# One block for the second attention and the second feed-forward: the norm reads the attention's result in PSUM, and the rank products start with the rows' high halves

## The chip, the cores and the metric

The kernel runs on the eight cores of one Trainium2 chip, one program on all of them. Each core has a matrix engine (TensorE, PE in the profile, with its weight loads as PEld), a vector engine (VectorE, DVE), a scalar engine (ScalarE, ACT), GpSimd (POOL) and SyncE (SP), which here only issues transfers. They run side by side, each its own list of instructions in order, and wait for each other by semaphores. The metric is the time on the device, in microseconds, of the slowest core. The cores do the same amount of work on different rows and don't exchange anything.

## The reference, cut to what matters

Two layers, each a cross attention and a feed-forward, all with a residual. The change lies between the last two lines: the end of the second attention and the first part of the second feed-forward, which mixes eight experts of low rank.

```python
x = x + _L0_xattn_ref(_layernorm(x), ctx, ctx, mask, ...)
x = x + _L0_ffn_ref(_layernorm(x), ...)
x = x + _L1_xattn_ref(_layernorm(x), ctx, ...)          # ends with: out @ wo
x = x + _L1_ffn_ref(_layernorm(x), ...)

def _L1_ffn_ref(x, ...):                                # E=8 experts, K=2 chosen, rank R=64, I=896
    conf = sigmoid(x @ conf_W.T + conf_b)
    top_bids, sel = top_k(conf * expert_wealth, K)
    routing = softmax(top_bids)
    base_g, base_u = x @ base_gate, x @ base_up
    for e in range(E):
        g = base_g + x @ gate_A[e] @ gate_B[e] * SCALING
        u = base_u + x @ up_A[e] @ up_B[e] * SCALING
        h = silu(g) * u
        oe = h @ base_down + h @ down_A[e] @ down_B[e] * SCALING
        out = out + sum(routing * (sel == e))[..., None] * oe
```

## The kernel before, in words

A core has 128 rows of 256 numbers in the second layer's feed-forward. There is no scheduler: the order of every engine's instructions is the order in which the functions write them, and every wait is written out. Each stage is a block (`nc.Block()`): at the end of one all engines meet at a barrier and branch to their part of the next. PSUM has eight banks of 128x512 numbers of 4 bytes. Matrices are multiplied as pairs of bf16 halves: a value is split in a high half (rounded to bf16) and a low half (the rest), and `TERMS = ((0, 0), (0, 1), (1, 0))` are the three products of halves that are summed.

`second_attention` ends with `output_heads` (L1305): the heads' products with `WO` are summed in bank 7, on top of the residual. Then the vector engine copies bank 7 to `XO` in SBUF (L1183), and the block ends.

`second_ffn` is the next block. In order of time:

- The norm: `bn_stats` of `XO` (L1475), `bn_aggr` (L1477), the root on the scalar engine (L1419), its inverse (L1479), and the normalised rows `xn` (L1480, named `xnD` in the trace). The scalar engine then brings in its table for Exp (L79, `bring_table`: a table load and a one-column activation).
- The matrix engine, in the meantime, does the `wealth` product (L1567) and six products of zeros (`keep_warm`, L85), which only keep it busy. It then turns the rows over (L1571, two transposes to one bank), starts the confidences with their bias (L1573) and does two more warm products.
- The vector engine copies the turned rows to `hf` (L1486), the scalar engine rounds them to the high halves in `hT` (L1422, `hTd` in the trace), and the vector engine makes the low halves (L1488).
- Confidences (L1577) from `hf`, then Exp (L1424), and on the vector engine 13 small operations (L1492 to L1502) that find the two best experts of each row and leave the choice in `RT`.
- Meanwhile the rank products `ranks_up` (L1586): 24 matmuls each for gate and up, all three terms of one 128-column tile after the other. Their results are rounded (`z`, L1432, L1508).
- `RT` is turned over (L1604), then come base(0) (12 matmuls, L1597, tile 0 of the shared gate and up products), the eight products that spread the choice over the ranks (`pick`, L1610), their copy `MK` (L1440), and the masked ranks `zm` (L1513, four operations). base(1) to base(3) are issued behind the picks.
- `experts(m)` (L1639): 24 matmuls for each of seven tiles of the hidden width. Behind experts(0) stands `shares` (L1620, base(4), L1625), the weights of the two chosen experts, then base(5) and base(6), then experts(1), and on through the down projections `down` (L1648) and `gather` (L1654) to the end.

`BASE_BANKS` says in which PSUM bank each base(m) is summed, and `lora(m, w)` gives the bank of `experts(m)`: 2 and 3 for even m, 4 and 5 for odd m.

Of the kernel before, what the change touches and what calls it, by code (L numbers as in the profile page):

```python
# [8 lines left out]
ALU = mybir.AluOpType  # L9
# [3 lines left out]
P = 128  # L13
# [896 lines left out]
def second_attention(p):  # L910
# [3 lines left out]
    with ExitStack() as c:  # L914
# [19 lines left out]
            p.sems(c, "var6 sd6 xn6 dch6 tr6 hhi6 hlo6 tab6 kp6 ksq6 kms6 krms6 kinv6 kdiag6 krep6 krot6 kt6 ktlo6 v6 vout6 vlo6 lo6 "  # L934
                      "qp6 qsq6 qss6 qrms6 rq6 qt6 qtlo6 xq6 late6 s6 nb6 e6 sum6 on6 oT6 kT6 phi6 plo6 pv6 ohi6 olo6 y6")
        UPD = [(x, w, k) for x, w in TERMS for k in range(KD)]
# [17 lines left out]
        with nc.Block() as block:  # L954
            @block.sync
            def _(sp):
                load_weights(p, sp, "WB WD WDA WDB")

            @block.gpsimd
            def _(g):  # L960
                for cc in range(2):
                    g.wait_ge(s_kt, cc + 1)
                    split_in_place(g, p.KT[:, 2 * cc:2 * cc + 2, T1:T1 + S, :]).then_inc(s_ktlo, 1)
                def queries(u):
                    g.wait_ge(s_qt, u + 1)
                    split_in_place(g, QT[:, REP1 * u:REP1 * u + REP1, :, :]).then_inc(s_qtlo, 1)

                def turn_queries(u):
                    late = Chain(g, s_late, 3 * (u - 2))
                    g.wait_ge(s_xq, u - 1)  # L970
                    for i, table in enumerate((CQ, SQ2)):
                        late.add(g.tensor_tensor(four(QX[:, u - 2, i, :]), four(QX[:, u - 2, i, :]), over(table, 4), ALU.mult))
                    late.wait()
                    late.link(g.tensor_tensor(words_f32(QT[:, REP1 * u:REP1 * u + REP1, :, :]), four(QX[:, u - 2, 0, :]), four(QX[:, u - 2, 1, :]), ALU.add))
                    split_in_place(g, QT[:, REP1 * u:REP1 * u + REP1, :, :]).then_inc(s_qtlo, 1)

                queries(0)
                queries(1)
                g.wait_ge(s_tab, 5)
                turn_queries(2)  # L980
                turn_queries(3)
                split_late(p, g, slice(0, None))

            @block.scalar
            def _(act):
                norm_roots(p, act, s_var, s_sd)
                act.wait_ge(s_tr, 1)
                act.activation(hT[:, 0, :, :], bank[0][:, :].rearrange("p (k n) -> p k n", k=KD), ACT.Copy).then_inc(s_hhi, 1)
                for cc in range(2):
                    act.wait_ge(s_kp, cc + 1)  # L990
                    act.activation(sq[:, cc, :], bank[2 + cc][:, :], ACT.Square).then_inc(s_ksq, 1)

                def squares(u):
                    act.wait_ge(s_qp, u + 1)
                    act.activation(room[:, (2 + u) % 4, :], Qb(u)[:, :], ACT.Square).then_inc(s_qsq, 1)

                squares(0)
                act.wait_ge(s_kms, 1)
                act.activation(p.krms[:, 0, :], bank[0][:, 0:2 * KV1], ACT.Sqrt, bias=p.eps[:, 2:3]).then_inc(s_krms, 1)
                for u in range(1, KV1):  # L1000
                    squares(u)
                    if u >= 2:
                        act.activation(QX[:, u - 2, 0, :], Qb(u)[:, :], ACT.Copy)
# [15 lines left out]
                def high(u, k):  # L1019
                    i = NKT * u + k  # L1020
                    act.wait_ge(s_kT, i + 1)
                    if i >= 4:
                        act.wait_ge(s_pv, i - 3)
# [745 lines left out]
```

## Time and profile before

| | |
|---|---|
| time, median of 3 runs (lowest to highest) | 211.12 us (210.71 to 211.37) |
| profiled execution: its own time | 212.25 us |
| its span on the slowest core, core 1 (all cores 205.4 to 210.5) | 210.5 us |
| PE busy | 185.3 us, 88% of the span, 1518 matmuls |
| DVE busy | 141.5 us, 67% |
| ACT busy | 95.7 us, 45% |
| POOL busy | 91.2 us, 43%, nothing after 157.2 us |
| second attention ends, on core 1 | 159.8 us |
| second feed-forward | 160.6 us to the end |

The profiled execution is one run of the program; its span goes from the first to the last instruction of the slowest core, and its own time holds 1.75 us more, around the span. All times below are microseconds from the start of core 1's span. A view by time merges like instructions into one line. The end of a matmul is modelled, so matmuls of one line follow each other at a shorter pitch than the length of one: six warm products take 1.47 us, though one is shown with 0.38 us.

### The profile page before, as it was taken

Reading aid. Unit: us, or ns where it says so; the run is one execution under the profiler, and the core shown is the slowest. Engines: PE = TensorE matmul, PEld = TensorE weight load, DVE = VectorE, ACT = ScalarE, POOL = GpSimd, SP = SyncE. Lnnn points to the kernel's source line nnn. Section 1 sums busy time; section 2 is a strip of 40 time slices with the busy share of each in tenths; the row PEclk is TensorE's granted clock in tenths of the full one; section 3 lists DMA queues with packets and bytes.
Section 4 is the critical chain, followed back from the end, with each engine's and each line's share of the span. In section 5 each row is a group of like instructions: output and inputs, shape, how many; then the busy total and the mean of one; then the engine's idle time right before and its main releaser. Section 6 shows DMA issues by size and latency. Waiting matters only on the chain. (4 is left out here: it accounts for less than half of the span.)

```text
span 210.5 us, 3884 instructions; the slowest of 8 cores (205.4 to 210.5 us)
## 1 busy us (share of the span) xinstructions
PE 185.3 (88%) x1518; PEld 132.6 (63%) x1518; DVE 141.5 (67%) x316; ACT 95.7 (45%) x195; POOL 91.2 (43%) x105
## 2 busy tenths in 40 slices
PE   7069889999799979677899988999998999999994
PEld 2038665764547643337885466677875889888872
DVE  6266589685694779754998657758464761856663
ACT  3010359985535541512438656564626374322310
POOL 8995338797000300300058999999980000000000
PEclk9855899999999999859999999999999999999999
DMA  5899999960000000039999000000000000000000
GB/s 149 246 306 330 338 265 328 317 242 15 2 3 0 0 0 0 3 103 288 298 310 315 12 3 0 3 0 0 3 0 2 3 3 0 0 3 2 3 0 25
DMA packets 11608, 20.61 MB, mean 98 GB/s; under 512 B 1732, under 2 KB 7494, under 8 KB 11334
## 3 DMA queue, kind: packets, MB, share of 16 engines
q1 hardware_dynamic: 10374, 19.48, 29.5%
q10 hardware_dynamic: 928, 0.79, 1.3%
q0 software_dynamic: 288, 0.10, 0.4%
q8 instruction: 12, 0.20, 0.4%
q14 instruction: 6, 0.05, 0.1%
HBM read 20.33 MB, written 0.13 MB: 97 GB/s over the span
## 5 line engine op out<-in xcount | busy, mean ns | idle before, releaser
L826 POOL TENSOR_TENSOR kv_room<-kv_room 128x512 bf16<-128x512 f32 x6 | 6.6, 1118 | 52.2 <-POOLq L271 19.4
L463 DVE TENSOR_REDUCE NM<-pair 128x2 bf16<-128x512 f32 (+1 forms) x24 | 15.8, 688 | 5.8 <-PE pair L578 3.8
L1639 PE MATMUL d<-zm,WB 128*128 128x256 bf16 x168 | 19.3, 273 | 0.3 <-DVE zm L1513 0.3
L1639 PEld LDWEIGHTS d<-zm,WB 128*128 128x128 bf16 x168 | 16.3, 98 | 2.3 <-issue 0.5
L1016 ACT ACTIVATE E<-c,bias,rq 128x512 f32<-128x512 f32 x16 | 12.3, 774 | 4.9 <-DVE bias L1108 4.9
L1117 DVE TENSOR_TENSOR ropeT<-c,ropeT 128x512 bf16<-128x512 f32 x16 | 10.7, 685 | 5.6 <-ACT ropeT L1024 5.6
L826 POOL TENSOR_TENSOR WB<-WB 128x448 bf16<-128x448 f32 x16 | 14.3, 937 | 0.0
L1024 ACT ACTIVATE ropeT<-c 128x512 bf16<-128x512 f32 x16 | 9.2, 599 | 9.4 <-PE c L1260 9.4
L1248 PE MATMUL c<-kv_room,QT 128*128 128x512 bf16 x48 | 13.0, 387 | 0.1
L79 ACT ACT_TABLE_LOAD x8 | 10.3, 1283 | 3.6 <-issue 3.4
L1273 PE MATMUL c<-kv_room,ropeT 128*128 128x128 bf16 x144 | 10.1, 218 | 1.3 <-DVE ropeT L1117 1.2
L1273 PEld LDWEIGHTS c<-kv_room,ropeT 128*128 128x128 bf16 x144 | 8.9, 96 | 2.8 <-DVE ropeT L1117 1.8
L85 PE MATMUL pair<-warm 128*128 128x512 bf16 x31 | 9.4, 452 | 1.3 <-POOL warm L294 1.3
L1103 DVE TENSOR_REDUCE nm<-c 128x1 f32<-128x512 f32 x16 | 10.5, 680 | 0.1
L1654 PE MATMUL d<-WQ,WDA 128*128 128x256 bf16 x84 | 10.3, 272 | 0.0
L1260 PE MATMUL c<-identf,E 128*128 128x128 f32 x64 | 9.1, 273 | 0.0
L388 ACT ACTIVATE kv_room<-pair 128x512 f32<-128x512 f32 x15 | 8.0, 620 | 2.5 <-PE pair L602 2.5
L826 POOL TENSOR_TENSOR WQ<-WQ 128x4096 bf16<-128x4096 f32 x1 | 7.0, 7016 | 4.4 <-DMA WQ<-WQ_in 4.4
L1654 PEld LDWEIGHTS d<-WQ,WDA 128*128 128x128 bf16 x84 | 8.2, 97 | 1.0
L476 DVE CAST Qt<-pair 2x512 bf16<-2x512 f32 x8 | 5.6, 697 | 3.9 <-PE pair L592 3.8
L367 ACT ACTIVATE Qt<-pair,cols 99x512 bf16<-99x512 f32 x8 | 5.6, 708 | 5.4 <-PE pair L534 5.4
L580 PE MATMUL pair<-Km,Qt 99*128 99x512 bf16 x16 | 6.1, 380 | 1.7 <-DVE NM L463 1.7
(308 smaller groups left out, 480.5 us busy)
## 6 DMA issues: line engine op xcount, KB each, us to landing
WB<-WB_in SPq DMA_DIRECT2D x1, 3584.0 KB, 16.2
WQ<-WQ_in SPq DMA_DIRECT2D x1, 2048.0 KB, 16.1
WO<-WO_in SPq DMA_DIRECT2D x1, 2048.0 KB, 19.7
WG<-WG_in SPq DMA_DIRECT2D x1, 1792.0 KB, 15.2
WDA<-WDA_in SPq DMA_DIRECT2D x1, 1792.0 KB, 24.5
raw<-w12T_in SPq DMA_DIRECT2D x1, 1408.0 KB, 15.3
WA<-WA_in SPq DMA_DIRECT2D x1, 1024.0 KB, 22.5
WD<-WD_in SPq DMA_DIRECT2D x1, 896.0 KB, 19.6
```

The costliest lines, as they stand in the source:

```text
L79: act.activation(p.idle[:, :], p.eps[:, 0:1], function)
L85: pe.matmul(out, p.warm[:, 0:P], p.warm[:, :], start=True, stop=True)
L463: v.tensor_reduce(out, src, AX.X, ALU.max, negate=True).then_inc(s_fa, 1)
L826: return g.tensor_tensor(half(words, 1), words_f32(words), half(words, 0), ALU.subtract)
L1016: act.activation(E[:, u % 2, h, :], Sb(h)[:, :], ACT.Exp, bias=bias[:, u % 2, h:h + 1], scale=rq[:, 1, REP1 * u + h:REP1 * u + h + 1], acc ...
L1024: act.activation(PTs[:, i % 4, 0, :], turned(u, k)[:, :], ACT.Copy).then_inc(s_phi, 1)
L1103: ch.add(v.tensor_reduce(nm[:, u % 2, h:h + 1], Sb(h)[:, :], AX.X, ALU.max, negate=True))
L1117: v.tensor_tensor(PTs[:, i % 4, 1, :], turned(u, k)[:, :], PTs[:, i % 4, 0, :], ALU.subtract).then_inc(s_plo, 1)
L1248: pe.matmul(Sb(h)[:, :], half(QT[:, REP1 * u + h, :, :], x), half(p.KT[:, u, :, :], y), start=(i == 0), stop=False)
L1273: mm = pe.matmul(bank[6][:, h * P:(h + 1) * P], PTs[:, i % 4, x, h * P:(h + 1) * P], half(p.V[:, k, u * HD1:(u + 1) * HD1, :], y), start=( ...
L1639: mm = pe.matmul(lora(m, w), half(p.WB[:, w, t, m * P:(m + 1) * P, :], x), zm[:, y, w, t, :], start=(i == 0), stop=(i == 3 * ET1 - 1))
L1654: mm = pe.matmul(ranks(t), half(p.WDA[:, m, t * P:(t + 1) * P, :], x), HW[:, y, m, :], start=(m == 0 and i == 0), stop=(m == MT1 - 1 and i ...
```

## The change

The two functions get one block between them, so that there is no barrier and only one branch between the attention and the feed-forward. The attention's copy of bank 7 to `XO` is gone: `bn_stats` waits for the attention's last matmul and reads bank 7, as the normalisation does, and the scalar engine copies bank 7 to `XO` once `xn` is there. The six warm products ahead of the transposes become eight, in bank 2. The two transposes go to two banks (`across`). The scalar engine takes the high halves straight from PSUM, one bank at a time, while the vector engine copies the other bank to `hf`; the table for Exp comes after both. The matrix engine starts with the terms of `ranks_up(0)` that need only high halves, 16 matmuls; then come the confidences, the eight matmuls with low halves, and `ranks_up(1)` in the same manner. Its accumulation is started once per bank. base(4) moves from `shares` to behind base(3) and from bank 6 to bank 5, base(5) and base(6) to banks 6 and 7.

Of the diff the lines are shown that differ in more than their indentation; the semaphores' names and the line numbers of loops are cut.

```diff
-def second_attention(p):
+def second_attention(p, block):
...
+        p.attended, p.s_attended = bank[7][:, 0:D], s_y
...
-        with nc.Block() as block:
...
                 attended_pair(0)
                 attended_pair(1)
-                v.wait_ge(s_y, 1)
-                v.tensor_copy(p.XO[:, :], bank[7][:, 0:D]).then_inc(s_dch, 1)
...
-def second_ffn(p):
+def second_ffn(p, block):
...
+        across = [bank[1][:, 0:P], bank[6][:, 0:P]]
...
-        BASE_BANKS = (6, 7, 1, 4, 6, 7, 6)
+        BASE_BANKS = (6, 7, 1, 4, 5, 6, 7)
...
-        with nc.Block() as block:
...
                 act.activation(ls[:, 0:1], mv[:, 1:2], ACT.Sqrt, bias=p.eps[:, 0:1]).then_inc(s_sd, 1)
-                bring_table(p, act, ACT.Exp)
+            act.wait_ge(s_xn, 1)
+            act.activation(p.XO[:, :], p.attended, ACT.Copy).then_inc(s_kept, 1)
+            act.wait_ge(s_tr, 1)
+            act.activation(hT[:, 0, 0, :], across[0], ACT.Copy).then_inc(s_hhi, 1)
                 act.wait_ge(s_hf, 1)
-                act.activation(hT[:, 0, :, :], hf[:, :, :], ACT.Copy).then_inc(s_hhi, 1)
+            act.activation(hT[:, 0, 1, :], across[1], ACT.Copy).then_inc(s_hhi, 1)
+            bring_table(p, act, ACT.Exp)
...
-                v.bn_stats(st[:, :], p.XO[:, :]).then_inc(s_st, 1)
+            v.wait_ge(p.s_attended, 1)
+            v.bn_stats(st[:, :], p.attended).then_inc(s_st, 1)
...
-                v.tensor_scalar(xn[:, :], p.XO[:, :], mv[:, 0:1], ls[:, 1:2], ALU.subtract, ALU.mult).then_inc(s_xn, 1)
+            v.tensor_scalar(xn[:, :], p.attended, mv[:, 0:1], ls[:, 1:2], ALU.subtract, ALU.mult).then_inc(s_xn, 1)
...
-                v.tensor_copy(hf[:, :, :], bank[1][:, 0:KD * P].rearrange("p (k n) -> p k n", k=KD)).then_inc(s_hf, 1)
+            v.tensor_copy(hf[:, 1, :], across[1]).then_inc(s_hf, 1)
                 v.wait_ge(s_hhi, 1)
+            v.tensor_copy(hf[:, 0, :], across[0]).then_inc(s_hf, 1)
+            v.wait_ge(s_hhi, 2)
+            v.wait_ge(s_hf, 2)
...
-                keep_warm(p, pe, bank[7][:, :], 6)
+            keep_warm(p, pe, bank[2][:, :], 8)
...
-                keep_warm(p, pe, bank[7][:, :], 2)
-                pe.wait_ge(s_hf, 1)
-                for k in range(KD):
-                    mm = pe.matmul(bank[0][:, E1:2 * E1], hf[:, k, :], p.confT[:, k, :], start=False, stop=(k == KD - 1))
-                mm.then_inc(s_lg, 1)
-                keep_warm(p, pe, bank[7][:, :], 1)
+            keep_warm(p, pe, bank[2][:, :], 2)
                 pe.wait_ge(p.split_done, p.HAVE["WA"])
-                pe.wait_ge(s_hlo, 1)
+            pe.wait_ge(s_hhi, 2)
...
-                def ranks_up(w):
+            def ranks_up(w, terms, first):
                     for t in range(ET1):
-                        for i, (x, y, k) in enumerate([(x, y, k) for x, y in TERMS for k in range(KD)]):
-                            mm = pe.matmul(bank[4 + w][:, t * P:(t + 1) * P], half(p.WA[:, k, w, t * P:(t + 1) * P, :], x), hT[:, y, k, :], start=(i == 0), stop=(i == 5))
-                    mm.then_inc(s_zp, 1)
+                    for x, y in terms:
+                        for k in range(KD):
+                            mm = pe.matmul(bank[4 + w][:, t * P:(t + 1) * P], half(p.WA[:, k, w, t * P:(t + 1) * P, :], x), hT[:, y, k, :],
+                                           start=(first and t == 0 and (x, k) == (0, 0)), stop=(not first and t == ET1 - 1 and k == KD - 1))
+                return mm
...
-                ranks_up(0)
-                ranks_up(1)
+            high_first = ((0, 0), (1, 0))
+            ranks_up(0, high_first, True)
+            pe.wait_ge(s_hf, 2)
+            for k in range(KD):
+                mm = pe.matmul(bank[0][:, E1:2 * E1], hf[:, k, :], p.confT[:, k, :], start=False, stop=(k == KD - 1))
+            mm.then_inc(s_lg, 1)
+            pe.wait_ge(s_hlo, 1)
+            ranks_up(0, ((0, 1),), False).then_inc(s_zp, 1)
+            ranks_up(1, high_first, True)
+            ranks_up(1, ((0, 1),), False).then_inc(s_zp, 1)
...
                 base(3)
+            pe.wait_ge(s_zlo, 2)
+            base(4)
...
                     pe.transpose(bank[0][0:2, 0:P], share[:, :], p.identf[:, :]).then_inc(s_shT, 1)
-                    base(4)
                     pe.wait_ge(s_bev, 3)
...
-                        if m == 1 and w == 0:
-                            pe.wait_ge(s_bev, 4)
+                    if m == 1:
+                        pe.wait_ge(s_bev, 4 + w)
...
-        second_attention(p)
-        second_ffn(p)
+        with nc.Block() as block:
+            second_attention(p, block)
+            second_ffn(p, block)
```

The order on the matrix engine, from the attention's last products to the first of base(0). In brackets stands what an instruction waits for: xn9 is `s_xn`, hf9 `s_hf`, hlo9 `s_hlo`, hhi9 `s_hhi`. Before:

```order
L1564 UNCONDITIONAL_BRANCH [waits barrier_Pool_Activation_PE_DVE_SP_release]
L1567 MATMUL d<-wealth,ones 128x8 [waits in_conf]
L85 MATMUL d<-warm 128x512 x6
L1571 MATMUL d<-identf,xnD 128x128 [waits xn9]
L1571 MATMUL d<-identf,xnD 128x128
L1573 MATMUL d<-confb,ones 128x8
L85 MATMUL d<-warm 128x512 x2
L1577 MATMUL d<-confT,hf 128x8 [waits hf9]
L1577 MATMUL d<-confT,hf 128x8
L85 MATMUL d<-warm 128x512
L1586 MATMUL d<-hTd,WA 128x128 [waits hlo9,split_done]
L1586 MATMUL d<-hTd,WA 128x128 x47
```

The same place on the same engine after the change:

```order
L1573 MATMUL d<-wealth,ones 128x8 [waits in_conf]
L85 MATMUL d<-warm 128x512 x8
L1577 MATMUL d<-identf,xnD 128x128 [waits xn9]
L1577 MATMUL d<-identf,xnD 128x128
L1579 MATMUL d<-confb,ones 128x8
L85 MATMUL d<-warm 128x512 x2
L1588 MATMUL d<-hTd,WA 128x128 [waits hhi9,split_done]
L1588 MATMUL d<-hTd,WA 128x128 x15
L1609 MATMUL d<-confT,hf 128x8 [waits hf9]
L1609 MATMUL d<-confT,hf 128x8
L1588 MATMUL d<-hTd,WA 128x128 [waits hlo9]
L1588 MATMUL d<-hTd,WA 128x128 x31
```

Of two branches with a barrier between them one branch without a wait is left, just ahead of the first row shown. Two warm products have come ahead of the transposes and one has gone behind the confidences, and the confidences stand behind 16 of the 48 rank products instead of ahead of all.

The order on the scalar engine from the end of the attention to Exp (`conf`). Before:

```order
L954 UNCONDITIONAL_BRANCH
L1416 UNCONDITIONAL_BRANCH [waits barrier_Pool_Activation_PE_DVE_SP_release]
L1419 ACTIVATE lsD<-mvD,eps 128x1 [waits var9]
L79 ACT_TABLE_LOAD
L79 ACTIVATE idle<-eps 128x1
L1422 ACTIVATE hTd<-hf 128x256 [waits hf9]
L1424 ACTIVATE conf<-d 128x8 [waits lg9]
```

After:

```order
L1414 UNCONDITIONAL_BRANCH
L1417 ACTIVATE lsD<-mvD,eps 128x1 [waits var9]
L1419 ACTIVATE XO<-c 128x256 [waits xn9]
L1421 ACTIVATE hTd<-d 128x128 [waits tr9]
L1423 ACTIVATE hTd<-d 128x128 [waits hf9]
L79 ACT_TABLE_LOAD
L79 ACTIVATE idle<-eps 128x1
L1426 ACTIVATE conf<-d 128x8 [waits lg9]
```

The table load has moved from ahead of the high halves to behind them, and the copy of the attention's result has come in.

## Rows read from the trace of the kernel before

**Rows 1.** Chain that ended last, core 1, feed-forward: start, length, what.
```profile
164.24 2.84 PE d L1586 x48
167.09 0.27 PE d L1604
...
171.02 2.78 PE d L1639 x24
...
176.67 5.24 PE d L1639 x48
```

**Rows 2.** View by time: start, length, engine, line, operation, idle before it.
```profile
157.62 2.20 PE L1305 MATMUL c<-WO,room 128*128 128x256 bf16 x18
...
159.86 0.42 DVE L1183 COPY XO<-c 128x256 f32<-128x256 f32 x1 [1.20 <-PE c L1305]
...
160.61 0.43 DVE L1475 BATCH_NORM_STATS2 stD<-XO 128x6 f32<-128x256 f32 x1 [0.32 <-PEq L954]
160.61 0.35 PE L1567 MATMUL d<-wealth,ones 1*128 1x8 f32 x2 [0.79 <-PEq L954]
...
160.90 1.47 PE L85 MATMUL d<-warm 128*128 128x512 bf16 x6
...
161.60 1.28 ACT L79 ACT_TABLE_LOAD   x1
...
161.82 0.41 DVE L1480 TENSOR_SCALAR xnD<-XO,mvD,lsD 128x256 f32<-128x256 f32 x1
...
162.28 0.44 PE L1571 MATMUL d<-identf,xnD 128*128 128x128 f32 x2
```

**Rows 3.** View by time, from the turned rows to Exp.
```profile
162.76 0.42 DVE L1486 COPY hf<-d 128x256 f32<-128x256 f32 x1 [0.31 <-PE d L1571]
162.90 0.20 ACT L79 ACTIVATE idle<-eps 128x1 f32<-128x1 f32 x1
...
162.97 0.60 PE L85 MATMUL d<-warm 128*128 128x512 bf16 x2
...
163.24 0.59 PEld L1577 LDWEIGHTS d<-confT,hf 128*128 128x128 f32 x4 [0.16 <-DVE hf L1486]
...
163.67 0.43 DVE L1488 TENSOR_TENSOR hTd<-hf,hTd 128x256 bf16<-128x256 f32 x1 [0.48 <-ACT hTd L1422]
...
163.95 0.18 ACT L1424 ACTIVATE conf<-d 128x8 f32<-128x8 f32 x1 [0.32 <-PE d L1577]
```

**Rows 4.** View by time, from the choice of experts to the masked ranks.
```profile
166.66 0.23 DVE L1500 TENSOR_SCALAR RT<-order,best 128x8 f32<-128x8 f32 x1
...
167.12 0.60 ACT L1432 ACTIVATE z<-d 128x512 bf16<-128x512 f32 x1 [0.74 <-PE d L1586]
...
167.61 0.25 ACT L1437 ACTIVATE RTb<-d 16x128 bf16<-16x128 f32 x1
...
167.97 0.61 PE L1610 MATMUL d<-RTb,pick 16*128 16x128 bf16 x8
...
168.51 2.19 PE L1597 MATMUL d<-hTd,WG 128*128 128x128 bf16 x36
169.58 2.50 DVE L1513 TENSOR_TENSOR zm<-z,MK 128x1024 bf16<-128x1024 bf16 x4 [1.15 <-ACT MK L1440]
```

**Rows 5.** View by time, the shares behind experts(0).
```profile
173.64 0.27 PE L1620 MATMUL d<-identf,share 128*2 128x128 f32 x1
...
173.95 0.27 ACT L1449 ACTIVATE shareT<-d 2x128 f32<-2x128 f32 x1 [1.77 <-PE d L1620]
174.51 0.71 PE L1625 MATMUL d<-shareT,pickw 2*128 2x128 f32 x4
```

**Rows 6.** Stretches of PE: length, busy, granted clock, DMA share, GB/s.
```profile
5.30:10.40 5.10, 0.05 (x1) 0.86 0.88 244
10.40:22.50 12.10, 10.13 (x34) 0.50 1.02 323
```

**Rows 7.** View by time, an idle stretch at full clock.
```profile
75.70 0.40 PE L785 MATMUL pair<-identb,hq 128*128 128x128 bf16 x4 [0.73 <-DVE hq L746]
```

More of the change, by code:

```diff
@@ L1365, in second_ffn, with _, queries, turn_queries @@
-def second_ffn(p):
+        @block.sync
+        def _(sp):
+            load_weights(p, sp, "WB WD WDA WDB")
+        @block.gpsimd
+        def _(g):
+            for cc in range(2):
+                g.wait_ge(s_kt, cc + 1)
+                split_in_place(g, p.KT[:, 2 * cc:2 * cc + 2, T1:T1 + S, :]).then_inc(s_ktlo, 1)
+            def queries(u):
+                g.wait_ge(s_qt, u + 1)
+                split_in_place(g, QT[:, REP1 * u:REP1 * u + REP1, :, :]).then_inc(s_qtlo, 1)
+            def turn_queries(u):
+                late = Chain(g, s_late, 3 * (u - 2))
+                g.wait_ge(s_xq, u - 1)
+                for i, table in enumerate((CQ, SQ2)):
+                    late.add(g.tensor_tensor(four(QX[:, u - 2, i, :]), four(QX[:, u - 2, i, :]), over(table, 4), ALU.mult))
+                late.wait()
+                late.link(g.tensor_tensor(words_f32(QT[:, REP1 * u:REP1 * u + REP1, :, :]), four(QX[:, u - 2, 0, :]), four(QX[:, u - 2, 1, :]), ALU.add))
+                split_in_place(g, QT[:, REP1 * u:REP1 * u + REP1, :, :]).then_inc(s_qtlo, 1)
+            queries(0)
+            queries(1)
+            g.wait_ge(s_tab, 5)
+            turn_queries(2)
+            turn_queries(3)
+            split_late(p, g, slice(0, None))
@@ L1396, in second_ffn @@
         bank = [p.ps(f"d{i}", [P, 512], c) for i in range(8)]
[L1397 removed]
+        across = [bank[1][:, 0:P], bank[6][:, 0:P]]
+        (s_kept, s_st, s_var, s_sd, s_xn, s_dch, s_tr, s_hf, s_hhi, s_hlo, s_lg, s_wl, s_wt, s_conf, s_diff, s_ex, s_rt, s_rtT, s_rtc, s_sh, s_shT, s_shc, s_zp, s_zhi, s_zlo,
          s_mkp, s_mk, s_wp, s_wrep, s_zm, s_bs, s_bev, s_lo, s_gl, s_ul, s_sil, s_hw, s_hs, s_hwhi, s_hshi, s_hwlo, s_hslo,
          s_yp, s_ys, s_yhi, s_ylo, s_y, s_x) = \
[L1400 removed]
+            p.sems(c, "kept9 st9 var9 sd9 xn9 dch9 tr9 hf9 hhi9 hlo9 lg9 wl9 wt9 conf9 diff9 ex9 rt9 rtT9 rtc9 sh9 shT9 shc9 zp9 zhi9 zlo9 mkp9 mk9 wp9 wrep9 zm9 "
                       "bs9 bev9 lo9 gl9 ul9 sil9 hw9 hs9 hwhi9 hshi9 hwlo9 hslo9 yp9 ys9 yhi9 ylo9 y9 x9")
```

1170 lines of the change are left out of this document (573 added, 597 removed).

## The prediction

> **What bounds the kernel now.** I read four views of core 1. First the chain of waits that ended last: from the start of the second feed-forward it stands on TensorE nearly throughout, with MK and zm as the only long pieces elsewhere ahead of the experts [rows 1]. From experts(1) on TensorE works without a gap up to the last down projection, so what moves the start of experts(1) moves the end by as much. Then the view by time around the change. It shows that two strings run side by side from the last output product (ends 157.62 + 2.20 = 159.82) to that place.
>
> The matrix string: transposes at 162.28, 48 rank products from 164.24, the turning of RT at 167.09, the picks at 167.97, base(1) to base(3) from 168.51, experts(0) at 171.02 [rows 1, 2, 4]. The routing string: confidences, Exp at 163.95, small VectorE operations one after another, RT finished at 166.66 + 0.23 = 166.89 [rows 3, 4]. The rank products' modelled end is 164.24 + 2.84 = 167.08 and the turning of RT starts at 167.09, only 0.20 us after RT was done. Both strings arrive at that instruction within 0.2 us of each other. So a gain on the rank products alone is worth at most that, and any delay of Exp is paid in full. This is the reading on which everything below rests: the question is when Exp starts, not when the rank products start.
>
> **Ahead of the transposes.** Removed are the copy to XO (0.42) and the barrier with a branch (0.32 of idle on VectorE), together 160.61 - 159.86 = 0.75 us from the last product to bn_stats [rows 2]. The statistics now start at about 159.86, and if their steps keep their lengths xn is done at 162.23 - 0.75 = 161.48 and the transposes could start at 161.53. Reading PSUM instead of SBUF I cost at nothing: the normalisation of 256 columns from SBUF took 0.41, the copy of 256 columns from PSUM 0.42 [rows 2]. The Trainium skill (VectorE: DVE Perf Modes, "Why PSUM operands drop a tier") says that an fp32 operand in PSUM keeps VectorE at its plain rate while one in SBUF may go at twice that. By it xn would be some 0.1 us later; the two rows, equal within 0.01, don't bear that out here.
>
> But TensorE doesn't wait for xn alone, it has warm products ahead. Two products take 0.60 and six 1.47, so one more costs 0.87/4 = 0.218 [rows 2, 3]. The wealth product starts 0.29 before the first of them. Eight and the wealth product need 0.29 + 8 x 0.218 = 2.03 us. The wealth product can't start much before the modelled end of the output products: at the earliest 159.70 (one pitch, 2.20/18 = 0.12, before the end), at the latest 160.05, if the whole 0.32 that VectorE sat at the barrier is the branch's and falls on TensorE. I take 159.76, nearer to no bubble, as a queue can hold the branch behind matmuls still at work. The transposes then start at 161.79 (bounds 161.73 and 162.08), 0.49 earlier than before, and the warm products, not xn, set it. The copy of the attention's result on ScalarE runs from 161.52 to about 161.94, while the transposes run: nothing, as the turned rows come only 0.48 after the transposes' start [rows 2, 3]. If the warm products weren't there, that copy would end just at the turned rows.
>
> **From the transposes to Exp.** Call the transposes' start T. On ScalarE: the turned rows can be read at T + 0.48, as VectorE did (162.28 to 162.76) [rows 2, 3]. Two roundings of 128 columns follow. The nearest row from PSUM is 0.27 for 128 columns [rows 5]; from above it is the 0.42 that VectorE takes for 256 [rows 3]. With 0.27 each and 0.04 between them they end at T + 1.06. Only now comes the table for Exp, 1.28, and its one-column activation, 0.20 [rows 2, 3]: Exp can start at T + 2.60. Before, this load ran from 161.60 to 162.88, behind the norm's root and beside xn and the transposes: its cover is what the change takes away. On TensorE: the first rank product comes 0.14 after the rounding it waits for, as before (163.67 + 0.43 = 164.10 to 164.24), so at T + 1.20; the two warm products are out of the way by then. A rank or base product costs (2.84 - 2.19)/12 = 0.054 [rows 1, 4], so 16 take 0.87 to T + 2.07. From the load of the confidences' weights to Exp is 163.95 - 163.24 = 0.71 [rows 3]: Exp at T + 2.78, or some hundredths less, as a weight load may run ahead. I take T + 2.75 = 164.54. Before it was 163.95. Exp is later by 0.59; bounds: T = 161.53 and ScalarE alone, +0.18; T = 162.08 with 2.80 and 0.1 longer roundings each, +1.1.
>
> The Trainium skill (ScalarE: Activation LUTs, "What ACT_TABLE_LOAD costs") gives the load 1283 ns, as the row does, and a drain of about 1380 ns with it. By that the Exp would be later by a further 1.4. In the row the one-column activation starts at 162.90, 0.02 after the load's 1.28 is over, so no such wait is seen; it stays as a small rival.
>
> **From Exp to experts(1).** RT and its turning move with Exp: 167.09 + 0.59 = 167.68. The rank products are issued by T + 1.20 + 48 x 0.054 + 0.34 for the confidences (an estimate, half of 0.71) = 165.9, modelled end 0.2 later: 1.0 us earlier than before, and TensorE then stands idle for some 1.7 us. That is where the gain of the high halves goes. A small one is left: ScalarE's second z (167.12 + 0.60) held up the copy RTb, whose turned row was there at 167.36, to 167.61 [rows 4]; now z is long done. base(0) fills most of that time on TensorE, so I count 0.10. The picks start at 167.97 + 0.59 - 0.10 = 168.46, base(1) at 169.00, and with base(4) four tiles are issued: 2.19 + 0.65 = 2.84, modelled end 171.84, next product about 0.16 before that, 171.68. The masked ranks: 169.58 + 0.49 + 1.25 (two of four) = 171.32, and 0.19 later, as before, 171.51. experts(0) therefore starts at 171.68 behind base(4), 0.66 later than 171.02.
>
> Behind experts(0) base(4) is missing (-0.65), and what it covered shows: the share's turning, its copy, the products. Before, 173.64 to 174.51 = 0.87 lay between them; the bare string is 0.31 + 0.27 and about 0.06 = 0.64 [rows 5]. Gain 0.23. experts(1) starts 0.66 - 0.23 = 0.43 later. Its second half now waits for base(4)'s copy, 0.4 us of ScalarE work that is done during base(5) and base(6).
>
> **Sum.** +0.43: 212.25 + 0.43 = 212.68 for the profiled execution, 1.13 above the median runs; on their median 211.12 + 0.43 = 211.55. With the bounds of Exp's delay +0.02 to +0.94, so 211.1 to 212.1. A difference under 0.3% (0.63 us, 210.49 to 211.75) is about what a measurement of this kernel can't tell from no change.
>
> **Rivals.**
> *The head start passes* (18%): Exp isn't late, by something the rows don't show, and TensorE goes from the rank products straight to RT at about 166.2. Then experts(0) starts at 171.68 - 167.68 + 166.2 = 170.2, 0.8 earlier, and with the shares' 0.23 the end is 1.0 earlier: 210.1. For it: the rank products were as late as RT before. Against it: it needs RT 0.8 us earlier than before, and neither the table load nor the 16 products ahead of the confidences can be hidden.
> *The branch and the warm products hold the transposes* (25%), the slower side: TensorE pays the branch after the output products in full and starts the wealth product and its eight fillers at 160.05. T = 162.08, Exp +0.93 (with 2.80), end +0.77: 211.9, and 212.1 with longer roundings. It decides from T = 162.0 on, where +0.63 is passed. For it: TensorE waited 0.79 at that place, more than VectorE's copy and sum can explain to the hundredth. Against it: the branch now waits for nobody.
> *A longer table switch* (5%): one more 1.28 ahead of Exp would make +0.43 + 1.28 = +1.7, 212.8. The activation right behind the load speaks against it.
> *The clock falls in the new idle stretch* (4%). The granted clock was at 0.50 (1.2 GHz) for 12.1 us after TensorE had idled for 5 us [rows 6], while 0.73 us of idle at 75.0 left it at full [rows 7]; 1.7 us lies between. Twelve microseconds at 0.50 would cost up to 6: 217.5.
>
> **Chances.** My case has 48%. The 80% range goes from 210.5 to 212.3: it leaves out most of the first rival and the last two. The first gives faster 0.17 (a part of it ends within 0.3%), mine and the weaker half of the second same 0.50, the rest slower 0.33.
>
> **What would show it.** bn_stats at 0.04 after the last output product; transposes between 161.7 and 162.1 right behind a warm product; roundings near 0.27; the table load directly behind the second and Exp about 2.75 after the transposes; TensorE idle for 1 to 2 us ahead of the turning of RT; experts(0) behind base(4) rather than behind zm; share to its products 0.6. I am wrong if Exp starts earlier than 164.0, if no idle stands ahead of RT's turning, or if the part before 159.8 changes.

## The result: slower by 0.9%, and where the time went

The changed kernel takes 212.55 us (median of 7 runs, 211.00 to 213.04) against 211.20 us for the kernel before in the same comparison. The ratio is 1.0087, 95% interval 1.0045 to 1.0128, so 0.9 to 2.7 us more. Any kernel here runs now and then in a slower state; the ratios leave such runs out and the medians don't, so the two need not agree. In a second comparison (e5 below) the ratio was 1.0146 (1.0100 to 1.0193). I had forecast 211.55 us and no difference that can be measured; the time lies outside the range of 210.5 to 212.3.

| | before | after |
|---|---|---|
| time, median | 211.12 us (3 runs), 211.20 (7 runs) | 212.55 us |
| profiled execution: its own time, its span | 212.25, 210.5 us | 212.52, 210.7 us |
| PE busy | 185.3 us, 88% | 186.9 us, 89% |
| DVE, ACT busy | 141.5, 95.7 us | 139.9, 96.3 us |

The spans of two single executions say little here, since the part up to the attention's end, which is the same work in both kernels, ended anywhere between 153.9 and 159.8 us on the sixteen profiled cores. So I compare a stretch that begins behind it: from the modelled end of the attention's last output product to the first product of the shares (L1625 before, L1639 after), the work the change touches. Behind it, the rest of the span is 35.9 to 36.0 us on every core of both kernels.

| start, us behind the last output product | before, 8 cores | after, 3 cores | after, 5 cores |
|---|---|---|---|
| bn_stats | 0.78 to 0.79 | 0.04 | 0.04 |
| transposes | 2.46 | 1.98 | 1.98 |
| first rank product | 4.41 | 3.15 | 3.15 |
| Exp of the confidences | 4.13 | 4.64 | 4.64 |
| RT's turning | 7.27 | 7.78 | 7.78 |
| experts(0) | 11.20 | 11.89 | 13.52 |
| first product of the shares | 14.69 | 15.23 | 16.86 |

Two losses show: 0.54 us on all cores, and 1.63 us more on five of the eight. The view by time of core 5, one of the five, after the change:

```profile
157.91 0.43 DVE L1478 BATCH_NORM_STATS2 stD<-c 128x6 f32<-128x256 f32 x1 [1.20 <-PE c L1303]
...
159.12 0.54 DVE L1483 TENSOR_SCALAR xnD<-c,mvD,lsD 128x256 f32<-128x256 f32 x1
...
159.86 0.38 PE L1577 MATMUL d<-identf,xnD 128*128 128x128 f32 x2
...
160.28 0.28 ACT L1421 ACTIVATE hTd<-d 128x128 bf16<-128x128 f32 x1 [0.19 <-PE d L1577]
...
160.60 0.28 ACT L1423 ACTIVATE hTd<-d 128x128 bf16<-128x128 f32 x1
160.90 1.28 ACT L79 ACT_TABLE_LOAD   x1
...
161.02 1.05 PE L1588 MATMUL d<-hTd,WA 128*128 128x128 bf16 x16
...
161.91 0.56 PE L1609 MATMUL d<-confT,hf 128*128 128x8 f32 x4
...
162.33 1.95 PE L1588 MATMUL d<-hTd,WA 128*128 128x128 bf16 x32
162.51 0.18 ACT L1426 ACTIVATE conf<-d 128x8 f32<-128x8 f32 x1
...
165.22 0.23 DVE L1506 TENSOR_SCALAR RT<-order,best 128x8 f32<-128x8 f32 x1
...
165.65 0.27 PE L1617 MATMUL d<-identf,RT 128*16 128x128 f32 x1 [1.37 <-DVEq L1510]
...
167.07 4.48 PE L1602 MATMUL d<-hTd,WG 128*128 128x128 bf16 x48
...
171.39 2.78 PE L1653 MATMUL d<-zm,WB 128*128 128x256 bf16 x24
```

The rank products start early, at 161.02 (1.26 us earlier than before, counted from the last output product). But the confidences stand in their middle, at 161.91, Exp comes at 162.51, and TensorE then waits 1.37 us for RT. The line to look at is the one before the last: 48 base products take 4.48 us, where 36 took 2.19 [rows 4]. At the pace of the 36 they should take 2.84, and on core 0, whose clock held, they took 2.85. The granted clock tells why. Stretches of TensorE on core 5, and the answering ones of core 0, where nothing fell (length, busy, granted clock, DMA share, GB/s):

```profile
161.00:164.20 3.20, 3.20 (x53) 1.00 0.03 5
164.20:165.65 1.45, 0.08 (x2) 1.00 0.00 0
165.65:167.40 1.75, 1.75 (x27) 1.00 0.00 0
167.40:170.90 3.50, 3.50 (x38) 0.51 0.00 0
170.90:174.00 3.10, 3.10 (x35) 1.00 0.02 5
```

```profile
161.90:163.30 1.40, 0.07 (x2) 1.00 0.00 0
163.30:165.10 1.80, 1.76 (x27) 1.00 0.00 0
165.10:168.60 3.50, 3.50 (x56) 1.00 0.00 0
```

The same program, the same idle stretch, and 38 products in 3.5 us at 0.51 (1.2 GHz) on one core against 56 at 1.00 (2.4 GHz) on the other. The clock was still full for about 1.8 us of work behind the idle and fell only then. Core 5 is also the slowest core of that execution, at 210.7 us; core 0 ended at 206.8. Of these 3.9 us only 1.63 are the fall; the rest lies ahead of the attention's end, 157.9 us on core 5 and 155.6 on core 0.

### The profile page after: what moved, and what is told of

It is laid out like the page before. It is cut to its first block, busy times and chain, and to the rows that moved or that the text cites. A ratio compares the mean times of both kernels' runs of the same rounds, so it can differ in the third digit from the quotient of the medians.

```text
span 210.7 us, 3879 instructions; the slowest of 8 cores (206.8 to 210.7 us)
## 1 busy us (share of the span) xinstructions
PE 186.9 (89%) x1519; PEld 134.4 (64%) x1519; DVE 139.9 (66%) x316; ACT 96.3 (46%) x197; POOL 91.2 (43%) x105
## 4 chain that ended last, share of the span: by engine, by line
PE 38%; DVE 10%; ACT 7%; issue 2%; DVEq 0%
PE d L1653 9%; PE d L1668 4%; PE c L1271 3%; PE d L1602 3%; ACT E L1016 3%; PE c L1303 3%; PE c L1246 2%; DVE ropeT L1117 2%; PE c L85 1%; PE c L1258 1%; PE d L1662 1%; PE d L85 1%; ACT ropeT L1024 1%; PE c L1225 1%; PE c L1290 1%
## 5 line engine op out<-in xcount | busy, mean ns | idle before, releaser
L826 POOL TENSOR_TENSOR WO<-WO 128x4096 bf16<-128x4096 f32 x1 | 7.0, 7017 | 3.3 <-DMA WO<-WO_in 3.3
```

The lines of the kernel that those rows point to most:

```text
L826: return g.tensor_tensor(half(words, 1), words_f32(words), half(words, 0), ALU.subtract)
```

## The experiments

Theory A: Exp's delay is the 0.54, and the idle that it leaves on TensorE lets the clock fall, the 1.63. The rivals were another cause of the fall, a norm that pays for reading PSUM what it saves, and TensorE's own work as the bound. All sixteen kernels but e7, e9, e10 and e16 start from the changed kernel; these four start from the one before. "Stretch" is the one above, read on each of the eight cores of the profiled execution. e7 to e16 ran only once or twice, so they are compared by their traces and not by their times.

| | stretch, us | cores with the clock at 0.50 in it | idle ahead of RT's turning | Exp |
|---|---|---|---|---|
| before | 14.69 | 0 of 8 | none | 4.13 |
| after | 15.23 or 16.86 | 5 of 8 | 1.37 | 4.64 |
| e5 the same again | 15.23 or 16.86 | 4 of 8 | 1.37 | 4.64 |
| e1 six fillers | 15.23 | 0 | filled | 4.64 |
| e8 three fillers | 15.23 | 0 | about 0.7 | 4.64 |
| e11 one filler | 15.23 | 0 | 1.16 | 4.64 |
| e3 bases first | 15.05 | 0 | filled | 4.64 |
| e12 base(4) back | 15.20 or 16.34 | 5 | 1.37 | 4.64 |
| e15 table early | 15.24 or 16.85 | 5 | 1.37 | 4.64 |
| e2 first part alone | 14.07 | 0 | none | 3.52 |
| e4 confidences ahead | 14.22 | 0 | filled | 3.79 |
| e6 both, mended | 13.93 | 0 | filled | 3.52 |
| e13 confidences ahead, idle | 15.20 | 0 | 1.30 | 3.79 |
| e14 first part, idle | 15.52 or 16.6 | 2 | 1.45 | 3.52 |
| e7 before, idle | 15.92 | 0 | 1.25 | 4.13 |
| e9 before, idle | 16.13 | 0 | 1.46 | 4.13 |
| e10 before, idle | 16.53 or 17.67 | 1 | 1.87 | 4.13 |
| e16 before, idle | 17.17 or 18.3 to 19.8 | 7 | 2.48 | 4.13 |

Which cores fall is not left open by the traces, and the counts out of eight must be read with it. On each core all changes of the granted clock, over the whole span, lie whole multiples of one length apart (within 0.002 us), so each core has its own series of such instants, and against the program the series stands differently on every core. Carried on through the stretch, it sorts the changed kernel, e5, e12 and e15 without an exception: on the 19 cores with an instant 1.44 to 1.92 us behind RT's turning the clock fell at that instant, and on the 13 others it didn't. The two ends are read off the falls themselves; what is sharp is that no core without a fall lies between them, the nearest being at 1.28 and 2.00. So a kernel tests the idle only on cores that have an instant there. The same bracket in the other runs:

| | idle, us | cores with an instant 1.44 to 1.92 us behind RT's turning | of them fell |
|---|---|---|---|
| e1, e3 | filled | 5 and 6 | 0 |
| e8 | about 0.7 | 5 | 0 |
| e11 | 1.16 | 2 | 0 |
| e7 | 1.25 | 0 | |
| e13 | 1.30 | 4 | 0 |
| after, e5, e12, e15 | 1.37 | 19 | 19 |
| e9 | 1.46 | 0 | |
| e14 | 1.45 | 1 | 1 |
| e10 | 1.87 | 1 | 1 |
| e16 | 2.48 | 1 | 1 |

Outside it the clock fell on one core of e14, at 1.38 us, and on six of e16, from 0.36 us ahead of RT's turning to 0.14 behind it.

### e1, e8, e11: the idle filled in the changed kernel

```diff
+            keep_warm(p, pe, bank[2][:, :], 6)      # e8: 3, e11: 1
             pe.wait_ge(s_conf, 1)
             pe.wait_ge(s_rt, 1)
```

> The changed kernel with six warm products of zeros (bank 2) put ahead of TensorE's wait for RT, nothing else. On each core I measure the stretch from the modelled end of the attention's last output product to the first product of the shares: before 14.69 us on all eight cores, changed 15.23 on three cores and 16.86 on the five whose granted clock fell to 0.50 behind the 1.4 us idle. Theory A (the idle ahead of RT lets the clock fall): six products of 0.22 fill 1.3 of the 1.4 us, the clock stays at 1.00 on every core in 160 to 172, and the stretch is 15.2 to 15.3 on all eight; the time is 1 to 1.6 us under the changed kernel's, about +0.5 us against before. Rival B (the clock falls for another reason, such as the rank products' density or the one missing barrier): some cores still show 0.50 and 16.9.

The view by time of e1, core 5, at the place:

```profile
161.49 1.95 PE L1588 MATMUL d<-hTd,WA 128*128 128x128 bf16 x32
163.27 1.46 PE L85 MATMUL d<-warm 128*128 128x512 bf16 x6
164.81 0.27 PE L1618 MATMUL d<-identf,RT 128*16 128x128 f32 x1
```

The stretch is 15.23 on all eight cores and the clock at 1.00: six products of zeros, which compute nothing, take away the whole second loss in the stretch and leave the first untouched. The time, though, missed: 212.26 us, ratio 1.0078 (1.0040 to 1.0116), not 1 us under the changed kernel. So the time of the slowest core doesn't confirm what the falls cost: with them gone the ratio is within the interval of the changed kernel's. The spans averaged over all eight cores and the compared runs follow the stretch better: against the kernel before they moved by +0.71 us in e1 (stretch +0.54), -0.69 in e2 (-0.62), +0.34 in e3 (+0.36), -0.34 in e4 (-0.47) and -0.64 in e6 (-0.76). What makes the slowest of the eight cores of e1 0.6 us later still, I can't name; its scatter comes from the part ahead of the attention's end.

> The changed kernel with three warm products ahead of the wait for RT: 0.65 us filled, 0.7 us idle left. Theory A says that it is the length of the idle that counts: fewer cores fall than the five of eight at 1.4 us, one or two or none; those that stay have 15.23. If five or more still fall, it is not the length.

> The changed kernel with one warm product ahead of the wait for RT, idle of about 1.15 us left. A1: none falls, as 1.15 is under the 1.25 at which none fell. A2: some may still fall. Stretch 15.23 where the clock holds.

None of eight fell in either, while 19 of 32 did with 1.37 us (with e5, e12 and e15). For e8 that is five tests, for e11 only two, as the table shows. (On cores 0 and 6 of e11 the filler's record is missing from the trace, and the idle reads 1.37 there.)

### e5: how often

> The changed kernel once more, on the same chip as the next ones, to count how often the clock falls and to have its cores' spans beside those of the kernel with six filler products. Theory A: per core the stretch is either 15.23 us (clock at 1.00 throughout) or 16.86 (about 3.4 us at 0.50 from 1 to 4 us behind the idle), and about half of the cores fall; the mean span over the eight cores is 0.54 + 0.6 x 1.63 = about +1.5 us against before, where the filler kernel had +0.7. Rival: all cores at 15.23 here would mean that the fall seen first was chance.

Four of eight fell. Ratio to before 1.0146 (1.0100 to 1.0193). The mean span over the cores was 208.47 us against 207.50, +0.97, less than the +1.5 I had expected from both losses; the slowest core, which decides, was 2.95 us later on the mean (212.68 against 209.73). With half of the cores falling, one of the late ones would nearly always be among them; only one of the compared executions left a trace, so this is argued and not shown.

### e2: the first part alone

```diff
-            act.wait_ge(s_xn, 1)
-            act.activation(p.XO[:, :], p.attended, ACT.Copy).then_inc(s_kept, 1)
-            act.wait_ge(s_tr, 1)
-            act.activation(hT[:, 0, 0, :], across[0], ACT.Copy).then_inc(s_hhi, 1)
+            act.activation(p.idle[:, 1:2], p.eps[:, 0:1], ACT.Exp)
             act.wait_ge(s_hf, 1)
-            act.activation(hT[:, 0, 1, :], across[1], ACT.Copy).then_inc(s_hhi, 1)
-            bring_table(p, act, ACT.Exp)
+            act.activation(hT[:, 0, :, :], hf[:, :, :], ACT.Copy).then_inc(s_hhi, 1)
+            act.activation(p.XO[:, :], p.attended, ACT.Copy).then_inc(s_kept, 1)
...
-            keep_warm(p, pe, bank[2][:, :], 8)
+            keep_warm(p, pe, bank[2][:, :], 6)
...
+            ranks_up(0)     # all three terms, behind the confidences, as before
+            ranks_up(1)
```

> Only the first part of the change: one block, no copy on VectorE, the norm reads bank 7, six warm products, the copy to XO on ScalarE behind the high halves. The table for Exp, the halves by way of hf in one bank, the confidences ahead of the rank products, all three terms of a tile together and base(4) in the shares are as before. Theory A (what made the changed kernel slower is Exp's delay and the idle it makes, both from the new order behind the transposes): this part is a gain of 0.5 to 0.65 us, stretch 14.0 to 14.2 on all cores, clock at 1.00. Rival B (reading PSUM in the norm, the branch or the lost barrier costs as much as it saves): stretch 14.6 or more.

As theory A expects: 14.07 on all cores, 0.62 under before, and a measured gain, 210.41 us, ratio 0.9952 (0.9916 to 0.9988). So the merged block and the norm in PSUM are good; all of the loss is in the order behind the transposes. Core 4 of e2 shows what this part pays: the normalisation from PSUM took 0.54 us against 0.41 from SBUF [rows 2], and now sets the transposes.

```profile
159.19 0.54 DVE L1480 TENSOR_SCALAR xnD<-c,mvD,lsD 128x256 f32<-128x256 f32 x1
...
159.79 0.44 PE L1571 MATMUL d<-identf,xnD 128*128 128x128 f32 x2
...
161.46 0.18 ACT L1423 ACTIVATE conf<-d 128x8 f32<-128x8 f32 x1
...
161.74 2.84 PE L1586 MATMUL d<-hTd,WA 128*128 128x128 bf16 x48
...
164.60 0.27 PE L1606 MATMUL d<-identf,RT 128*16 128x128 f32 x1
```

### e3: real work in the idle

```diff
+            base(0)
+            base(1)
             pe.wait_ge(s_conf, 1)
             pe.wait_ge(s_rt, 1)
             pe.transpose(bank[0][0:2 * E1, 0:P], RT[:, :], p.identf[:, :]).then_inc(s_rtT, 1)
-            base(0)
+            base(2)
```

> The changed kernel with base(0) and base(1), which need no RT, ahead of the wait for RT, and base(2) between RT's turning and the picks. Theory A: the same 1.4 us idle is filled by 24 real matmuls (1.3 us) instead of zeros, so the clock holds on all cores, and the four tiles behind the picks become two, so experts(0) waits for zm again instead of base(4): stretch 15.23 - 0.15 = 15.05 to 15.1, time about +0.4 us against before. If the clock falls anyway, 16.7 or more on some cores.

15.05 and no fall, as expected. The time was 211.77 us, ratio 1.0012 (0.9963 to 1.0062). e1, whose stretch is only 0.18 us longer and has no fall either, was at 1.0078, so differences of some tenths of a microsecond are not settled by the times. experts(0) starts 3.93 us behind RT's turning again, as before, instead of 4.11.

### e4, e15, e12: which part delays Exp

```diff
+            act.activation(p.idle[:, 1:2], p.eps[:, 0:1], ACT.Exp)     # e15: only this, and the copy to XO behind the halves
...
+            pe.wait_ge(s_hf, 2)                                       # e4: confidences ahead of the ranks,
+            for k in range(KD):                                       #     base(0) ahead of RT, base(1) behind
+                mm = pe.matmul(bank[0][:, E1:2 * E1], hf[:, k, :], p.confT[:, k, :], start=False, stop=(k == KD - 1))
             ranks_up(0, high_first, True)
```

> The changed kernel with the table for Exp right behind the norm's root, the copy to XO behind the high halves, the confidences ahead of all rank products, and base(0) ahead of the wait for RT, base(1) between RT's turning and the picks. Theory A (Exp's start sets the stretch): Exp starts 1.8 instead of 2.65 us after the transposes, RT is done 0.85 us earlier, TensorE comes to its turning about then, behind base(0); the stretch is 14.2 to 14.4, clock at 1.00, time 0.3 to 0.5 us under before. Rival B (the stretch is bound by TensorE's own work behind the transposes, not by Exp): stretch near 15.0.

> The changed kernel with the table for Exp right behind the norm's root and the copy to XO behind the high halves; the confidences stay behind 16 rank products. In the changed kernel the confidences were done 0.04 us ahead of Exp and the table 0.12, so with the table gone Exp is no more than 0.05 earlier (4.60 to 4.64; 4.7 if the roundings wait for the table) and the stretch stays at 15.23 or 16.86. If Exp came at 4.2 or earlier, the table alone would have set it. Idle as in the changed kernel, so by A2 and A3 alike about half of the cores fall.

The table alone changed nothing (4.64 in e15), as expected; with the confidences moved ahead as well Exp came at 3.79 and the stretch was 14.22. So with the table gone the confidences still hold Exp. The table would hold it nearly as long: on core 5 of the changed kernel ScalarE was busy with it until 162.39, 0.12 us before Exp. That both have to go rests on this row, as no run moved the confidences alone. The time of e4 was 210.66 us, ratio 0.9998 (0.9961 to 1.0035), where I had expected 0.3 to 0.5 us under before: the 0.47 us of the stretch don't show in the time. e15 also gives another count, 5 of 8 cores fallen.

> The changed kernel with base(4) back in the shares and its old banks, nothing else. By my sum the move made experts(0) later by 0.07 to 0.18 behind RT's turning and shortened the shares by 0.15 to 0.23, so it is worth about nothing: experts(0) 3.93 after RT's turning (4.11 changed), stretch 15.2 to 15.3 where the clock holds. The falls should be as many as in the changed kernel, 4 or 5 of 8, since the idle is the same.

At full clock base(4) is worth nothing in either place, 15.20 and 15.23. Where the clock fell (5 of 8), it cost 1.15 us here and 1.63 with base(4) ahead of experts(0): the move used up the 0.33 us in which TensorE otherwise waits for zm ahead of experts(0) (core 0 of e12), and that is most of the difference.

### e7, e9, e10, e16: the idle alone, in the kernel before

```diff
                     else:
+                        for _ in range(6):      # e9: 7, e10: 9, e16: 12
+                            ch.link(v.tensor_scalar(eq[:, :], conf[:, :], 1.0, None, ALU.add))
                         v.sem_inc(s_rt, 1)
```

> The kernel before with six small linked VectorE operations (128x8) put between the finished RT and its semaphore, so that TensorE stands idle ahead of RT's turning for about 1.2 to 1.4 us; nothing of the change is in it. Theory A (an idle of that length behind the rank products lets the clock fall on some cores, whatever made it): some of the eight cores show 0.50 for some 3.4 us and 1.6 us more than the others. Rival B (the fall needs something else of the change): all eight cores at 1.00, stretch 14.69 + 1.2 = 15.9.

No core fell at 1.25 us, where I had expected some to. By the table above this is no test of theory A: no core of e7 has an instant 1.44 to 1.92 us behind RT's turning.

> The kernel before with seven small linked VectorE operations ahead of RT's semaphore: TensorE idle for about 1.45 us, just over the changed kernel's 1.37. With six (1.25 us of idle) no core fell. Theory A1 (the length of the idle decides and the border lies between 1.25 and 1.37): some cores fall, stretch 16.1 or 17.7. Theory A2 (it is not the length alone, the changed kernel's confidences in the middle of the rank products count too): none falls, stretch 16.1 on all.

> The same with nine operations: idle of about 1.87 us in the kernel before. By A1 most cores fall (more than the half of the changed kernel); by A2 they may fall here and not with seven; if none falls at 1.87 either, the idle ahead of RT isn't what lets the clock fall in the changed kernel unless something ahead of it counts as well.

None at 1.46 and one at 1.87, where the changed kernel fell on more than half of its cores at 1.37. By the bare counts A1, length alone, seems out. But in e9 no core has an instant in the bracket of the table above, and in e10 only one has, the one that fell. These runs don't rule A1 out.

> The kernel before with twelve small linked operations, idle of about 2.5 us ahead of RT's turning. With 1.87 us one of eight fell. If the length counts beside whatever else there is, most or all fall here; the cost is 1.1 to 1.7 us on those that do (stretch 14.69 + 2.46 = 17.15 and 18.3 to 18.8).

Seven of eight, six of them with the clock at 0.50 for twice as long (about 6.8 us), starting at 9.37 to 9.87 us behind the last output product: on four cores still in the idle, ahead of RT's turning at 9.74, on two just behind it. The waits of e9 and e16, core 4, stand so in the view by time:

```profile
164.37 0.27 PE L1606 MATMUL d<-identf,RT 128*16 128x128 f32 x1 [1.46 <-DVEq L1506]
```

```profile
165.74 0.37 PE L1606 MATMUL d<-identf,RT 128*16 128x128 f32 x1 [2.47 <-DVEq L1506]
```

### e13, e14: what else counts

> The changed kernel with the table for Exp behind the root, the confidences ahead of all rank products, and four small linked VectorE operations ahead of RT's semaphore, so that RT is turned at about 7.75 us behind the last output product as in the changed kernel and TensorE idles about 1.35 us there. Theory A2 (the confidences in the middle of the rank products take part in the fall): no core falls, stretch 15.2 on all. Theory A3 (anything of the merged block ahead takes part): about half fall as in the changed kernel, 16.8.

> The kernel with only the first part of the change (merged block, norm from PSUM) and seven small linked VectorE operations ahead of RT's semaphore, idle about 1.4 us; all behind the transposes as in the kernel before. A2: no core falls, stretch 14.08 + 1.44 = 15.5. A3: some of the eight fall.

e13 has the merged block, the 16 products first, the table early as in e15, and 1.30 us of idle; the confidences (0.56 us of small fp32 products) no longer stand between the rank products. Core 2:

```profile
162.51 2.84 PE L1589 MATMUL d<-hTd,WA 128*128 128x128 bf16 x48
166.65 0.27 PE L1618 MATMUL d<-identf,RT 128*16 128x128 f32 x1 [1.30 <-DVEq L1511]
```

None of eight fell. e14, with the old order and 1.45 us, lost two of eight, which A2 didn't expect. By the bare counts, with the confidences ahead of the rank products 3 of 40 cores fell at 1.25 to 1.87 us of idle (e7, e9, e10, e13, e14), and with the confidences among them 19 of 32 at 1.37. Most of that difference is where the instants lay. Among the cores with an instant in the bracket the idle alone sorts all of them: none of 4 at 1.30 us, 19 of 19 at 1.37, 1 of 1 each at 1.45 and 1.87. So A2 is not shown. The confidences needn't stand among the rank products for a fall (e14, e10, e16), and whether they count at all rests on e13, whose idle was also 0.07 us shorter.

### e6: a version that beats both

```diff
 e2, and:
+            ranks_up(0, high_first, True)       # waits for the high halves, not the low ones
+            pe.wait_ge(s_hlo, 1)
...
+            base(0, (0,))                       # the gate half of the tile, ahead of RT
             (RT's turning)
-            base(0)
+            base(0, (1,))
+            base(1, (0,))
             (picks)
+            base(1, (1,))
             base(2), base(3), base(4)
```

> The merged block and the norm from PSUM with six warm products, the table, hf and the confidences as before, then the rank products with the high halves first as soon as these are rounded (without the wait for low halves), half of base(0) ahead of the wait for RT, one half of base(0) and of base(1) between RT's turning and the picks, base(4) behind base(3). Theory A (Exp's start sets RT, and TensorE's work behind it fits in its waits): Exp at 3.52 us as in the kernel with the first part alone, RT turned at 6.66, experts(0) 3.93 later at 10.59, and 3.34 instead of 3.49 to the shares' products: stretch 13.93, 0.76 under before, 0.14 under the first part alone. Rival B (TensorE's work is too much for the waits): experts(0) at 10.7 or later and stretch 14.05 or more.

13.93 on all cores, 0.76 under before. 210.45 us against 211.31, ratio 0.9945 (0.9905 to 0.9985). Core 1:

```profile
163.60 0.51 PE L1577 MATMUL d<-confT,hf 128*128 128x8 f32 x4
...
163.97 2.84 PE L1586 MATMUL d<-hTd,WA 128*128 128x128 bf16 x48
164.15 0.18 ACT L1423 ACTIVATE conf<-d 128x8 f32<-128x8 f32 x1
...
166.65 0.50 PE L1600 MATMUL d<-hTd,WG 128*128 128x128 bf16 x6
...
167.29 0.27 PE L1613 MATMUL d<-identf,RT 128*16 128x128 f32 x1
...
171.22 2.78 PE L1650 MATMUL d<-zm,WB 128*128 128x256 bf16 x24
```

The confidences go first, the rank products don't wait for the low halves, and what they save is filled with six base products, up to 0.15 us of RT's turning. e6 and e2 were timed on different chips, so the 0.15 us between them rests on the traces.

## Why the prediction was wrong, step by step

| step | predicted | measured |
|---|---|---|
| bn_stats behind the last output product | 0.04 | 0.04 |
| normalisation from PSUM | 0.41, cost nothing | 0.54 |
| transposes, set by the warm products | 1.97 | 1.98 |
| roundings of 128 columns | 0.27 | 0.28 |
| Exp, later than before by | 0.59 | 0.51 |
| idle ahead of RT's turning | 1.7 | 1.37 |
| RT's turning to the picks, gain | 0.10 | 0.01 |
| RT's turning to experts(0) (before 3.93) | 4.00 | 4.11 |
| experts(0) to the shares' products (before 3.49) | 3.26 | 3.34 |
| sum at full clock | +0.43 | +0.54 |
| the clock in the idle | 4%, up to 6 us | 19 of 32 cores, 1.63 us each (1.15 in e12) |

The reading on which it rested held: both strings met at RT's turning, the head start of the rank products came to an idle stretch, and Exp's delay was paid in full. So did the sum at full clock, 0.11 us short; that it came so near is in part luck, as Exp's delay was 0.08 us too large in it and the two terms behind RT's turning were 0.11 and 0.08 too small.

The step that failed is the rival "The clock falls in the new idle stretch", which the sum put at nothing. I had its place right and its chance and its price wrong. I priced it by the first fall of the trace, 12.1 us at 0.50 after 5 us of idle [rows 6]; here the low stretch was 3.4 us and cost 1.63. And I gave it 4%, with 0.73 us [rows 7] and 5 us as the only idle stretches that I looked at. The trace of the kernel before had the case between them. On core 1, the core that I read, the clock fell again at 87.5 us, and between rows 7 and that fall no idle stretch was longer than 1.00 us. Stretches of PE (length, busy, granted clock, DMA share, GB/s), and the view by time:

```profile
83.90:87.50 3.60, 2.26 (x20) 1.00 0.02 5
87.50:94.30 6.80, 5.47 (x17) 0.50 0.22 62
```

```profile
85.04 1.18 PE L806 MATMUL pair<-identb,h 128*128 128x128 bf16 x12 [1.00 <-DVE h L767]
86.57 2.41 PE L811 MATMUL pair<-W,h2T 128*128 128x256 bf16 x12 [0.34 <-ACT h2T L728]
90.28 3.14 PE L85 MATMUL c<-warm 128*128 128x512 bf16 x7 [1.30 <-PEq L705]
```

The other seven cores had idle stretches of 0.93 to 1.52 us at that place and kept the full clock there, while cores 0, 2, 3 and 4 had falls of their own between 55 and 113 us. So the same trace also showed that a fall comes on some cores only. With eight cores of which the slowest counts, even one in four would have weighed heavily. Had I added half of 1.63 to the sum, the forecast would have been 212.4.

How much of the missing microsecond is the clock's is not shown as firmly. In the stretch it is: 1.63 us on the cores that fell, nothing once the idle was filled. In the time it isn't: e1 has no falls and still measured 1.0078, at least 0.8 us more than before, where its stretch has 0.54.

Of the rest: reading PSUM in the normalisation cost 0.13 us. I had set two rows of different operations beside each other and found them equal. My estimate from the Trainium skill's rule (VectorE: DVE Perf Modes, "Why PSUM operands drop a tier"), which I had set aside, was about 0.1, and the trace agrees with it: 0.41 from SBUF, 0.54 from PSUM for the same operation. It cost nothing in the changed kernel, where the warm products set the transposes, and 0.13 in e2 and e6. The longer table switch did not appear: on core 5 the load ran from 160.90 to 162.18 and its one-column activation started at 162.19. The 0.10 for the picks failed because base(0), not the copy RTb, holds them: they start 0.87 us behind RT's turning with z out of the way and 0.88 with it. The chances were also summed wrongly: my case with 48% and half of the second rival's 25% make 60%, not the 0.50 that I gave to no difference.

What stays open: whether the confidences inside the rank products count at all or e13 was spared by its idle, 0.07 us shorter than the changed kernel's; and why the slowest core of e1 was later than its stretch explains.

## What to carry to other kernels

Where two strings meet, starting one earlier buys an idle engine, not time: look first for what sets the other, and don't put its work behind the one that is early. An idle stretch on TensorE is a risk by itself in a program whose slowest core counts: 1.37 us were enough here on 19 of 32 cores. Put independent matmuls there, or products of zeros if there are none. Before you take an idle stretch for harmless, look through the whole trace, on every core, for the places where the granted clock fell, and at the idle ahead of each. And before you compare how many cores fell in two kernels, see where on each core the clock could have changed. Compare parts of one engine's program from an event behind the scatter, core by core: eight cores agreed within 0.02 us where the times of whole runs scattered by two.

## What the hardware showed that I had not expected

- The granted clock fell 1.8 us of work after the idle had ended (core 5: idle to 165.65, full clock to about 167.4), stayed at 0.50 for 3.4 us and came back, on some cores and not on others of one execution. Which ones, the core's own series of instants told: 19 of 19 with an instant 1.44 to 1.92 us behind RT's turning, none of 13 without.
- Small differences of the idle went with all or nothing on the cores with such an instant: none of 2 at 1.16 us and none of 4 at 1.30 (there with the confidences moved, too), but 19 of 19 at 1.37. With 2.48 us in the kernel before, six cores fell already at the idle's end, for 6.8 us.
- A branch between two parts of one block costs TensorE almost nothing: core 5's wealth product started at 157.80, ahead of the last output product's modelled end, where the barrier had held it for 0.79 us [rows 2].
